# Two graph layers on eight cores: the low halves share their buffers with the raw units, and seven raw units can be under way

## The chip, the cores and the metric

The kernel runs on the 8 cores of one Trainium2 chip, each core with the same program on its own eighth of the nodes; the cores exchange nothing. The metric is the device time of the slowest core in microseconds (us). The cores 0 to 3 are on one die, 4 to 7 on the other.

## What is computed

`adj` is a dense 10000 x 10000 matrix of numbers from 0 to 1, `x` and the item features are 10000 x 128. Cut to what matters, the reference is

```python
h   = item_feat @ W_item.T + b_item
x1  = layernorm(x + relu(adj @ h + x @ W_user.T + b_user))
msg = x1 @ W + B
w   = where(adj < 1, exp(-(1/adj - 1)**2 / 0.5), 0)
out = layernorm(x1 + w @ msg)
```

The second layer needs `msg` of all nodes, so every core computes the first layer for all 10000 nodes and reads the whole of `adj` (400 MB in float32) for it; the second layer is computed for the core's own 1250 rows of `w` alone.

## The kernel before

The nodes are rolled so that a core's own 1250 come last. The contraction over the 10000 nodes is cut into 79 **tiles** of up to 128 rows, the output into 9 **blocks**: eight of 1024 columns and one of 558. A **unit** is what one load brings: two tiles of one block (128 partitions x 2048 elements, 1 MB) in blocks 0 to 7, three tiles of the narrow block 8, or one **own unit**, one tile of the core's own 1250 columns (128 x 1250, 625 KB). `Plan.place_units` puts the 79 own units between the others: 6 in block 0, 64 in blocks 1 to 7, 9 in block 8. There are 436 units in all, and every engine works through them in this one order, unit x after unit x - 1.

A unit goes through four engines:

- **SP** (the function `sync`, L481) issues the load of unit x into `raw[x % RAW]`, with RAW = 4. Before it SP waits until `low_ready` has reached x - 3, that is until the low half of unit x - 4, the former owner of the buffer, is made. SP's queue also holds the loads of the item features (`load_items`, L460, in block 0) and of `x_blk` (L474, once a block, which waits for the block before to be added up), each in its place between the units.
- **ACT** (L605) waits for the load and rounds the unit to `high[x % HALVES]`, HALVES = 3, in the matmul's format fp32r. Before it ACT waits until PE has multiplied unit x - 3.
- **DVE** (L768) subtracts: `low = raw - high`, into one of three buffers `low[x % HALVES]`, and increments `low_ready`.
- **PE** runs three passes over the unit: high by the features' high half (L818), high by their low half (L822), low by their high half (L827), 12 matmuls of 512 columns for a unit of two tiles. The last one increments `multiplied`. The passes add up in the PSUM banks `stream` (or `first_own` and `both_own` for an own unit).

Between the units stands the other work, at steps that `Plan.place_stages` lists: the features (block 0: items loaded, PE's L796, DVE's bias L630, ACT and DVE's split, and SP's next item load waits for PE's product), the messages of a finished block (ACT L553, DVE L681, PE's turns L874 and products L885, DVE's statistics), and for each own unit the weights: DVE masks them out of `raw` (L763) just ahead of that unit's subtraction, ACT and DVE take logarithm, exponentials and square (L582 to L598, L752), and PE applies them to a message (L862) later (54 of the 79 applies stand in blocks 1 to 7). Twelve tiles of weights that come too early are stored to DRAM by POOL and loaded again at the end (L491) into the raw buffers.

Of the kernel before, what the change touches and what calls it, by code (L numbers as in the profile page):

```python
# [191 lines left out]
def two_graph_layers(nc, adj, x_t, item_t, w_item_t, w_user_t, w_msg, b_item, b_user, b_msg, out):  # L192
    F32, F32R = mybir.dt.float32, mybir.dt.float32r
# [5 lines left out]
    P, BANK, OWN, WIDE = pl.P, pl.BANK, pl.OWN, pl.WIDE  # L199
# [3 lines left out]
    OWN_TILES = len(pl.own_tiles)  # L203
    EPS = 1e-5
    TINY = 2.0 ** -60
    RAW, HALVES, WBUFS, MSGS, ITEMS = 4, 3, 3, 16, 3
    SLOT = 2 * WIDE
    LAST = BLOCKS - 1
    assert pl.groups_first <= ITEMS
# [4 lines left out]
    with ctx:  # L214
        def sb(name, shape, dtype=F32):
            return ctx.enter_context(nc.sbuf_tensor(name, shape, dtype))
# [4 lines left out]
        def sem(name):  # L221
            return ctx.enter_context(nc.semaphore(name))

        feat_high = sb("feat_high", [P, TILES, D], F32R)
        feat_low = sb("feat_low", [P, TILES, D], F32R)
        raw = [sb(f"raw{i}", [P, SLOT]) for i in range(RAW)]
        high = [sb(f"high{i}", [P, SLOT], F32R) for i in range(HALVES)]
        low = [sb(f"low{i}", [P, SLOT], F32R) for i in range(HALVES)]
        weights = [sb(f"weights{i}", [P, OWN]) for i in range(WBUFS)]
        msg = sb("msg", [P, MSGS, D])  # L230
        y = sb("y", [D, OWN])
# [66 lines left out]
        low_ready = sem("low_ready")  # L298
        multiplied = sem("multiplied")
# [45 lines left out]
        def f32(ap):  # L345
            return ap.bitcast(F32)

        def width(x):
            b = pl.units[x][0]
            return OWN if b is None else pl.WIDTH[b]  # L350

        def area(x):

            tiles = pl.units[x][1]
            return TILE[tiles[0]], len(tiles) * width(x)

        def pieces(x):

            b = pl.units[x][0]
            if b is None:  # L360
                return [(sums_own(1, j), at, wide) for j, (at, wide, _) in enumerate(pl.OWN_PARTS)]
            return [(stream[j][:, 0:wide], at, wide) for _, j, at, wide, _ in pl.chunks[2 * b:2 * b + 2]]

        def adj_of(x):
            rows, cols = area(x)
            at = pl.offset[x]
            return adj[at:at + rows * cols].rearrange("(p n) -> p n", p=rows)
# [49 lines left out]
        def runs(tiles):  # L417

            found = []
            for i, t in enumerate(tiles):  # L420
                if found and found[-1][0] == TILE[t]:
                    found[-1][2] = i + 1
                else:
                    found.append([TILE[t], i, i + 1])
            return found
# [19 lines left out]
        def group(o):  # L445
            g = pl.groups[o]
            return range(g * TB, min((g + 1) * TB, TILES))
# [4 lines left out]
        @block.sync  # L452
        def _(sync):

            def load_items(o):
                if o >= ITEMS:
                    sync.wait_ge(feat_product, o - ITEMS + 1)
                cols = sum(TILE[t] for t in group(o))
                at = pl.TILE_AT[group(o)[0]]
                sync.dma_start(item[o % ITEMS][:, 0:cols], item_t[:, at:at + cols]).then_inc(items_loaded[o % ITEMS], 16)  # L460

            for x in range(UNITS):
                if x < pl.groups_first:
                    load_items(x)
                for o in pl.stage("item_load", x):
                    load_items(o)
                for b in pl.stage("x_load", x):
                    if b == LAST:
                        sync.wait_ge(feat_low_ready, GROUPS)
                        sync.dma_start(x_last, x_t[:, pl.BLOCK_AT[b]:pl.BLOCK_AT[b] + pl.WIDTH[b]]).then_inc(x_last_loaded, 16)  # L470
                    else:
                        if b > 0:
                            sync.wait_ge(y_ready, 2 * b)
                        sync.dma_start(x_blk[:, 0:WIDE], x_t[:, pl.BLOCK_AT[b]:pl.BLOCK_AT[b] + WIDE]).then_inc(x_loaded, 16)  # L474
                for _ in pl.stage("own_x_load", x):
                    sync.wait_ge(y_ready, 2 * LAST)
                    sync.dma_start(x_blk[:], x_t[:, pl.OTHERS:N]).then_inc(x_own_loaded, 16)
                if x >= RAW:
                    sync.wait_ge(low_ready, x - RAW + 1)
                rows, cols = area(x)  # L480
                sync.dma_start(raw[x % RAW][0:rows, 0:cols], adj_of(x)).then_inc(raw_loaded[x % RAW], 16)  # L481

            for slot in range(WBUFS):
                sync.wait_ge(weights_stored[slot], stores_of_slot[slot] * 16)
            for k, t in enumerate(pl.STORED):
                i = load_of[t]
                if k >= RAW:
                    sync.wait_ge(applied, apply_of[pl.STORED[k - RAW]] + 1)
                else:
                    sync.wait_ge(low_ready, i - RAW + 1)  # L490
                sync.dma_start(raw[i % RAW][0:TILE[t], 0:OWN], w_dram[k, 0:TILE[t], :]).then_inc(raw_loaded[i % RAW], 16)  # L491

            stores = 0
            for j, (_, _, held) in enumerate(pl.OWN_PARTS):
                sync.wait_ge(out_ready, j + 1)
                for rows, first, end in runs(held):
                    place = held[first] - pl.FIRST_OWN
                    at = pl.TILE_AT[held[first]] - pl.OTHERS
                    count = end - first
                    sync.dma_start(out[at:at + rows * count, :].rearrange("(t p) d -> p t d", p=rows),  # L500
                                   res[0:rows, place:place + count, :]).then_inc(out_stored, 16)
                    stores += 1
            sync.wait_ge(out_stored, stores * 16)
# [114 lines left out]
        def _(dve):  # L618
# [51 lines left out]
            for x in range(pl.LAST_X):  # L670
# [94 lines left out]
                if x < UNITS:  # L765
                    rows, cols = area(x)
                    dve.wait_ge(high_ready, x + 1)
                    nc.vector.tensor_tensor(low[x % HALVES][0:rows, 0:cols], raw[x % RAW][0:rows, 0:cols],  # L768
                                            f32(high[x % HALVES][0:rows, 0:cols]), ALU.subtract).then_inc(low_ready, 1)

            dve.wait_ge(applied, TILES)
# [14 lines left out]
        def _(pe):  # L786
# [17 lines left out]
            for x in range(pl.LAST_X):  # L804
                if x < UNITS:
                    b, tiles = pl.units[x]
                    rows, wide_all = TILE[tiles[0]], width(x)
                    starts = x == (pl.first_own_unit if b is None else pl.block_start[b])
                    stops = x == (pl.last_own_unit if b is None else pl.block_end[b])
                    move_high, move_low = high[x % HALVES], low[x % HALVES]  # L810
                    pe.wait_ge(high_ready, x + 1)
                    if x <= pl.block_end[0]:
                        pe.wait_ge(feat_low_ready, max(group_of[t] for t in tiles) + 1)
                    for i, t in enumerate(tiles):
                        for j, (acc, at, wide) in enumerate(pieces(x)):
                            if b is not None and b > 0 and starts and i == 0:
                                pe.wait_ge(sums_out, 2 * (b - 1) + j + 1)
                            nc.tensor.matmul(acc, feat_high[0:rows, t, :], move_high[0:rows, i * wide_all + at:i * wide_all + at + wide],  # L818
                                             start=starts and i == 0, stop=False, skip_group_check=b is None)
                    for i, t in enumerate(tiles):  # L820
                        for acc, at, wide in pieces(x):
                            nc.tensor.matmul(acc, feat_low[0:rows, t, :], move_high[0:rows, i * wide_all + at:i * wide_all + at + wide],  # L822
                                             start=False, stop=False, skip_group_check=b is None)
                    pe.wait_ge(low_ready, x + 1)
                    for i, t in enumerate(tiles):
                        for acc, at, wide in pieces(x):
                            last = nc.tensor.matmul(acc, feat_high[0:rows, t, :], move_low[0:rows, i * wide_all + at:i * wide_all + at + wide],  # L827
                                                    start=False, stop=stops and i == len(tiles) - 1, skip_group_check=b is None)
                    last.then_inc(multiplied, 1)
# [17 lines left out]
                for t in pl.stage("apply", x):  # L847
                    i = apply_of[t]
# [106 lines left out]
```

## Time and profile before

| | |
|---|---|
| median of 3 runs | 1488.99 us (1487.04 to 1489.5) |
| the profiled execution's own time | 1496.89 us |
| its span on core 3, the slowest | 1494.6 us (the eight cores: 1478.7 to 1494.6) |
| PE busy | 1372.9 us, 92% |
| DVE busy | 1143.6 us, 77% |
| ACT busy | 1072.8 us, 72% |
| DMA | 428.58 MB, mean 287 GB/s |

All sums below are made against the profiled execution, whose own time is 2.3 us above its span and 7.9 us above the median. PE's busy time has modelled ends: matmuls overlap in the pipeline, so the interval from one start to the next, not the mean duration, is what one costs when nothing is waited for. Instructions overlap across engines, so a share of 92% beside 77% says little by itself; what an engine waited for, and in which stretch, says more.

### The profile page before, as it was taken

How to read it: one execution, taken by the hardware profiler on the slowest of the kernel's cores; microseconds unless marked ns; L12 is line 12 of the kernel's file. 1: busy time of each engine (PE TensorE's matmuls, PEld its weight loads, DVE VectorE, ACT ScalarE, POOL GpSimd, SP SyncE). 2: the span in 40 equal slices, each digit the busy share in tenths (PEclk: the TensorE clock that was granted, in tenths of full speed). 3: DMA queues.
4: the chain of work that ended last, by engine and by line, in shares of the span. 5: the costliest groups of instructions: out<-in, count | busy, mean ns of one | idle time of the engine just before them, and what ended most of it. 6: DMA issues, size and time to landing. Idle time of an engine off the chain costs nothing.

```text
span 1494.6 us, 14945 instructions; the slowest of 8 cores (1478.7 to 1494.6 us)
## 1 busy us (share of the span) xinstructions
PE 1372.9 (92%) x5920; PEld 1043.1 (70%) x5920; DVE 1143.6 (77%) x998; ACT 1072.8 (72%) x796; POOL 9.0 (1%) x22
## 2 busy tenths in 40 slices
PE   4659898999999999999999999999999999999987
PEld 4547666777777767776777677777776777677874
DVE  2437876977797788777888798878877898788763
ACT  2236765777777778778888788878777887788941
POOL 0000000000000000000000000000000000000000
PEclk9878999999999999999999999999999999999998
DMA  6558989899989999998999899989998989887763
GB/s 169 186 185 287 315 276 315 306 325 301 305 295 316 286 308 314 313 305 294 328 308 318 297 326 316 322 276 326 303 322 283 326 299 332 288 301 248 228 225 96
DMA packets 72168, 428.58 MB, mean 287 GB/s; under 512 B 8113, under 2 KB 10387, under 8 KB 33443
## 3 DMA queue, kind: packets, MB, share of 16 engines
q1 hardware_dynamic: 69171, 418.27, 83.6%
q0 software_dynamic: 2064, 9.04, 1.6%
q8 instruction: 46, 0.75, 0.2%
q10 hardware_dynamic: 864, 0.33, 0.2%
q14 instruction: 23, 0.19, 0.1%
HBM read 419.61 MB, written 8.00 MB: 286 GB/s over the span
## 4 chain that ended last, share of the span: by engine, by line
DMA 45%; DVE 21%; ACT 16%; PE 11%; issue 7%; SPq 0%; DVEq 0%; ACTq 0%
DMA raw<-adj 43%; DVE low L768 15%; ACT high L605 11%; PE second_own L862 2%; PE stream L818 2%; ACT weights L598 2%; PE stream L827 2%; PE stream L822 2%; DVE weights L763 2%; DVE weights L752 2%; DMA x_own<-item_t 1%; ACT weights L594 1%; ACT weights L590 1%; ACT weights L582 1%; PE both_own L862 1%
## 5 line engine op out<-in xcount | busy, mean ns | idle before, releaser
L768 DVE TENSOR_TENSOR low<-raw,high 128x2048 fp32r<-128x2048 f32 (+5 forms) x436 | 886.0, 2043 | 289.4 <-ACT high L605 288.4
L605 ACT ACTIVATE high<-raw 128x2048 fp32r<-128x2048 f32 (+5 forms) x436 | 742.4, 1713 | 345.4 <-DMA raw<-adj 329.7
L818 PE MATMUL stream<-high,feat_high 128*128 128x512 f32 (+5 forms) x1422 | 398.4, 402 | 55.8 <-ACT high L605 47.4
L827 PE MATMUL stream<-low,feat_high 128*128 128x512 f32 (+5 forms) x1422 | 384.5, 392 | 19.4 <-DVE low L768 18.7
L822 PE MATMUL stream<-high,feat_low 128*128 128x512 f32 (+5 forms) x1422 | 373.5, 385 | 0.0
L818 PEld LDWEIGHTS stream<-high,feat_high 128*128 128x128 f32 (+3 forms) x1422 | 257.3, 192 | 126.1 <-ACT high L605 77.8
L827 PEld LDWEIGHTS stream<-low,feat_high 128*128 128x128 f32 (+3 forms) x1422 | 255.7, 191 | 103.7 <-DVE low L768 58.3
L822 PEld LDWEIGHTS stream<-high,feat_low 128*128 128x128 f32 (+3 forms) x1422 | 263.9, 191 | 53.8
L862 PE MATMUL second_own<-weights,msg 128*128 128x512 f32 (+1 forms) x268 | 126.2, 593 | 0.0
L763 DVE SCALAR_TENSOR_TENSOR weights<-raw 128x1250 f32<-128x1250 f32 (+2 forms) x76 | 110.5, 1454 | 0.9 <-PE both_own L862 0.9
L598 ACT ACTIVATE weights<-weights 128x1250 f32<-128x1250 f32 (+2 forms) x79 | 97.5, 1235 | 1.0 <-DVE weights L763 0.7
L594 ACT ACTIVATE weights<-weights 128x1250 f32<-128x1250 f32 (+2 forms) x79 | 97.6, 1236 | 0.0
L862 PEld LDWEIGHTS second_own<-weights,msg 128*128 128x128 f32 (+1 forms) x268 | 47.0, 190 | 35.2 <-issue 32.0
L827 PE MATMUL first_own<-low,feat_high 128*128 128x512 f32 (+3 forms) x158 | 54.1, 424 | 17.1 <-DVE low L768 17.0
L752 DVE SCALAR_TENSOR_TENSOR weights<-weights 128x1250 f32<-128x1250 f32 (+2 forms) x40 | 58.1, 1453 | 0.0
L585 ACT ACTIVATE weights<-weights 128x1250 f32<-128x1250 f32 (+2 forms) x40 | 49.4, 1235 | 8.5 <-DVE weights L752 8.4
L818 PE MATMUL first_own<-high,feat_high 128*128 128x512 f32 (+3 forms) x158 | 52.6, 414 | 0.0
L822 PE MATMUL first_own<-high,feat_low 128*128 128x512 f32 (+3 forms) x158 | 50.2, 399 | 0.0
L590 ACT ACTIVATE weights<-weights 128x1250 f32<-128x1250 f32 (+2 forms) x39 | 48.1, 1235 | 0.0
L582 ACT ACTIVATE weights<-weights 128x1250 f32<-128x1250 f32 (+2 forms) x39 | 48.1, 1235 | 0.0
L862 PEld LDWEIGHTS both_own<-weights,msg 128*128 128x128 f32 (+1 forms) x134 | 25.5, 190 | 32.0 <-issue 32.0
L827 PEld LDWEIGHTS first_own<-low,feat_high 128*128 128x128 f32 (+3 forms) x158 | 23.6, 189 | 30.7 <-DVE low L768 28.8
(116 smaller groups left out, 549.9 us busy)
## 6 DMA issues: line engine op xcount, KB each, us to landing
raw<-adj SPq DMA_DIRECT2D x288, 1024.0 KB
raw<-adj SPq DMA_DIRECT2D x73, 625.0 KB
raw<-adj SPq DMA_DIRECT2D x24, 837.0 KB
raw<-adj SPq DMA_DIRECT2D x16, 896.0 KB
early_weights<-weights POOLq DMA_DIRECT2D x9, 625.0 KB, 9.4
raw<-early_weights SPq DMA_DIRECT2D x9, 625.0 KB
x_blk<-x_t SPq DMA_DIRECT2D x8, 512.0 KB, 7.7
raw<-adj SPq DMA_DIRECT2D x8, 512.0 KB
```

What stands on the lines that cost most here:

```text
L582: nc.scalar.activation(w, w, ACT.Exp, scale=-2.0).then_inc(weighted, 1)
L590: nc.scalar.activation(w, w, ACT.Square, bias=-1.0).then_inc(act_squared, 1)
L594: nc.scalar.activation(w, w, ACT.Exp, scale=-1.0).then_inc(inverted, 1)
L598: nc.scalar.activation(w, w, ACT.Ln, bias=TINY).then_inc(logged, 1)
L605: nc.scalar.activation(high[x % HALVES][0:rows, 0:cols], raw[x % RAW][0:rows, 0:cols], ACT.Copy).then_inc(high_ready, 1)
L752: nc.vector.scalar_tensor_tensor(w, w, 2.0, w, ALU.subtract, ALU.mult).then_inc(dve_squared, 1)
L763: nc.vector.scalar_tensor_tensor(w, r, 1.0, r, ALU.is_lt, ALU.mult).then_inc(masked, 1)
L768: nc.vector.tensor_tensor(low[x % HALVES][0:rows, 0:cols], raw[x % RAW][0:rows, 0:cols], f32(high[x % HALVES][0:rows, 0:cols]), ALU.subtra ...
L818: nc.tensor.matmul(acc, feat_high[0:rows, t, :], move_high[0:rows, i * wide_all + at:i * wide_all + at + wide], start=starts and i == 0, s ...
L822: nc.tensor.matmul(acc, feat_low[0:rows, t, :], move_high[0:rows, i * wide_all + at:i * wide_all + at + wide], start=False, stop=False, sk ...
L827: last = nc.tensor.matmul(acc, feat_high[0:rows, t, :], move_low[0:rows, i * wide_all + at:i * wide_all + at + wide], start=False, stop=st ...
L862: last = nc.tensor.matmul(sums_own(2, j), message(t), w[0:TILE[t], at:at + wide], start=i == 0 and j < 2, stop=i == TILES - 1, skip_group_ ...
```

## The change

The three `low` buffers as memory of their own go. There are seven raw buffers, laid out first in SBUF, and seven tensors `low0` to `low6` at the same addresses; DVE's subtraction now writes the low half of unit x over raw unit x. A raw buffer is therefore free only when PE has run the last pass over it: SP's wait on `low_ready` of the unit that held the buffer becomes a wait on `multiplied` of that unit, seven units back instead of four. The buffers take the same memory as before (4 raw and 3 low of 8 KB a partition). The mask of an own unit is still read from `raw` before the subtraction, in DVE's own order. ACT's rule (three high halves) is untouched, and so is the order of the instructions on every engine. The waits with which the stored weights come back at the end (L490, L491) change in the same way, and the first seven of the twelve loads find a buffer without waiting for an apply, not the first four.

```diff
-    RAW, HALVES, WBUFS, MSGS, ITEMS = 4, 3, 3, 16, 3
+    RAW, HALVES, WBUFS, MSGS, ITEMS = 7, 3, 3, 16, 3
...
+        raw_at = -(-nc.sbuf_base // 32) * 32
+        raw = [sb(f"raw{i}", [P, SLOT]) for i in range(RAW)]
+        low = [nc.alloc_sbuf_tensor_at(f"low{i}", [P, SLOT], F32R, offset=raw_at + i * SLOT * 4) for i in range(RAW)]
         feat_high = sb("feat_high", [P, TILES, D], F32R)
         feat_low = sb("feat_low", [P, TILES, D], F32R)
-        raw = [sb(f"raw{i}", [P, SLOT]) for i in range(RAW)]
         high = [sb(f"high{i}", [P, SLOT], F32R) for i in range(HALVES)]
-        low = [sb(f"low{i}", [P, SLOT], F32R) for i in range(HALVES)]
...
                 if x >= RAW:
-                    sync.wait_ge(low_ready, x - RAW + 1)
+                    sync.wait_ge(multiplied, x - RAW + 1)
                 rows, cols = area(x)
                 sync.dma_start(raw[x % RAW][0:rows, 0:cols], adj_of(x)).then_inc(raw_loaded[x % RAW], 16)
...
                 else:
-                    sync.wait_ge(low_ready, i - RAW + 1)
+                    sync.wait_ge(multiplied, i - RAW + 1)
...
-                    nc.vector.tensor_tensor(low[x % HALVES][0:rows, 0:cols], raw[x % RAW][0:rows, 0:cols],
+                    nc.vector.tensor_tensor(low[x % RAW][0:rows, 0:cols], raw[x % RAW][0:rows, 0:cols],
...
-                    move_high, move_low = high[x % HALVES], low[x % HALVES]
+                    move_high, move_low = high[x % HALVES], low[x % RAW]
```

## Rows read from the trace of the kernel before

**Rows 1.** The page's chain that ended last: shares of the span by engine.
```profile
DMA 45%; DVE 21%; ACT 16%; PE 11%; issue 7%; SPq 0%; DVEq 0%; ACTq 0%
```

**Rows 2.** The chain in order of time, one lap in block 3: start, us, what.
```profile
563.10 10.22 DMA raw<-adj
...
573.34 1.93 ACT high L605
...
575.29 2.30 DVE low L768
...
577.61 6.71 DMA raw<-adj
```

**Rows 3.** Waits, blocks 1 to 7 (228.4:1321.4): us in total, times, longest.
```profile
ACT high L605 <- DMA raw<-adj: 232.8, 162, 5.4
...
ACT high L605 <- PE stream L827: 7.5, 5, 3.6
```

**Rows 4.** Busy time of stretches: window, its us, the engines, PEclk, DMA share, GB/s.
```profile
13.60:149.40 135.80, 93.98 (x379) 75.88 (x380) 70.49 (x52) 56.94 (x44) 1.21 (x2) 0.84 0.63 211
149.40:228.40 79.00, 70.03 (x307) 52.02 (x305) 59.43 (x41) 51.59 (x38) 1.12 (x2) 1.00 0.91 298
...
228.40:1321.40 1093.00, 1053.70 (x4406) 791.57 (x4406) 894.22 (x697) 853.19 (x611) 4.30 (x8) 1.00 0.91 308
```

**Rows 5.** SP's own waits in the first part of block 0 (13.6:149.4).
```profile
SPq L460 <- PE second_own L796: 70.1, 7, 17.0
SPq L460 <- PE spare L796: 42.3, 7, 13.1
```

**Rows 6.** SP's own waits in blocks 1 to 7 (228.4:1321.4).
```profile
SPq L481 <- DVE low L768: 970.2, 351, 6.1
```

**Rows 7.** PE in order of time, block 4: start, us, matmuls.
```profile
846.15 1.07 PE L818 MATMUL stream<-high,feat_high 128*128 128x512 f32 x4
...
847.97 1.07 PE L827 MATMUL stream<-low,feat_high 128*128 128x512 f32 x4
848.87 1.07 PE L818 MATMUL stream<-high,feat_high 128*128 128x512 f32 x4
...
854.34 0.63 PE L818 MATMUL first_own<-high,feat_high 128*128 128x512 f32 x2
...
856.07 1.88 PE L862 MATMUL second_own<-weights,msg 128*128 128x512 f32 x4
```

**Rows 8.** DVE in order of time, the subtraction of the unit in rows 7.
```profile
843.79 2.29 DVE L768 TENSOR_TENSOR low<-raw,high 128x2048 fp32r<-128x2048 f32 x1 [0.64 <-ACT high L605]
```

**Rows 9.** Groups by shape, whole span: count, busy us, mean ns, idle before.
```profile
L763 DVE SCALAR_TENSOR_TENSOR weights<-raw 128x1250 f32<-128x1250 f32 x73 | 106.1, 1454 | 0.9 <-PE both_own L862 0.9
...
L752 DVE SCALAR_TENSOR_TENSOR weights<-weights 128x1250 f32<-128x1250 f32 x36 | 52.3, 1453 | 0.0
```

**Rows 10.** Twenty-microsecond stretches of block 4, same columns as rows 4.
```profile
739.30:759.30 20.00, 20.00 (x89) 15.79 (x90) 18.52 (x26) 16.50 (x14) 0.00 (x0) 1.00 0.89 293
...
779.30:799.30 20.00, 19.58 (x86) 15.44 (x85) 17.59 (x10) 15.84 (x11) 0.00 (x0) 1.00 0.98 338
...
839.30:856.50 17.20, 16.79 (x73) 12.95 (x72) 14.54 (x9) 11.85 (x10) 0.00 (x0) 1.00 0.79 273
```

**Rows 11.** One stretch of block 0, cores 4 and 5 of the eight.
```profile
150.00:187.00 37.00, 30.92 (x134) 22.87 (x133) 28.62 (x23) 23.98 (x18) 0.58 (x1) 0.95 0.97 319
...
150.00:187.00 37.00, 32.52 (x138) 25.80 (x139) 26.96 (x18) 24.41 (x18) 1.11 (x2) 0.91 0.97 281
```

**Rows 12.** Waits in block 8 (1321:1437).
```profile
ACT high L605 <- DMA raw<-adj: 5.5, 3, 2.6
```

**Rows 13.** PE in order of time at the end: two applies, one behind the other.
```profile
1448.80 1.88 PE L862 MATMUL second_own<-raw,msg 128*128 128x512 f32 x4
...
1450.90 1.88 PE L862 MATMUL second_own<-raw,msg 128*128 128x512 f32 x4
```

**Rows 14.** The page's costliest groups: PE's first pass, with its count.
```profile
L818 PE MATMUL stream<-high,feat_high 128*128 128x512 f32 (+5 forms) x1422 | 398.4, 402 | 55.8 <-ACT high L605 47.4
```

## The prediction

> **What bounds the kernel now.** I begin with the chain of work that ended last. Transfers hold 45% of it, DVE 21%, ACT 16%, PE only 11% [rows 1], although PE is busy 92% of the span. Followed in order of time, the chain is one lap over and over: a load, ACT's rounding, DVE's subtraction, and at once the next load into the same buffer [rows 2]. This lap took 563.10 to 577.61 = 14.5 us. Four buffers share it, so it can bring one unit in 14.5 / 4 = 3.6 us; blocks 1 to 7 need 1093.0 / 351 = 3.11 us for a unit on average (the 351 is the number of SP's waits, one for each load [rows 6]). A lap that takes longer than 12.4 us therefore sets the pace, and here one does.
>
> The waits of blocks 1 to 7 say the same from both ends: ACT waited 232.8 us, 162 times, for a load, and SP waited 970.2 of 1093 us for a low half [rows 3, 6]. So SP always has a load to issue and no buffer for it. PE was ACT's reason to wait for 7.5 us only [rows 3].
>
> Beside that, two resources are near their end. In blocks 1 to 7 PE is busy 1053.7 of 1093.0 us at clock 1.00, which is the 2.4 GHz level, and the DMA engines are busy 0.91 at 308 GB/s [rows 4]. Their load is uneven: 0.98 and 338 GB/s in one 20 us stretch, 0.79 and 273 GB/s in the last 17 us of the same block [rows 10], where units of one tile stand: four of those hold little more than half the bytes of four full units. The reader should see an early load limited by buffers, with transfers close behind as the next limit and PE behind those.
>
> **The change part by part.**
>
> *Buffers.* SP may be seven units ahead, not four, but the buffer is released by PE's last pass and not by DVE. For one unit the subtraction ended at 843.79 + 2.29 = 846.08 [rows 8], PE's third pass over it began at 847.97 and the next unit's first pass at 848.87 [rows 7]: the release comes some 2.9 us later, about one unit. Of three more buffers two are left. The lap of rows 2 becomes 14.5 + 2.9 = 17.4 us over seven buffers, 2.5 us a unit, below the 3.11 that are needed; to bind again at 3.11 it would have to last 21.8 us. ACT can be at most three units ahead of PE, so even when PE is furthest behind, SP has four units of loads to run. I take this limit as gone in blocks 1 to 7; what is late next is the transfers themselves.
>
> *Transfers flat out.* Blocks 1 to 7 move 308 x 1093.0 = 336.6 MB on core 3. How fast that goes without pauses no row shows for all cores at once in these blocks. From below: the stretch of block 0 in which the cores caught up had shares of 0.96 to 0.98 on all eight, and 281 to 319 GB/s, the ends shown in [rows 11]; the mean of the eight is 303. At 303 these blocks take 1111 us, 18 more than now. From above: 338 GB/s [rows 10] gives 996 us, 97 less. I take the middle of 303 and 335, 319 GB/s, since a core's fullest stretch is also one in which its neighbours may have been pausing: 336.6 MB / 319 = 1055 us, **38 us less**.
>
> The Trainium skill's page HBM Reference, section Specifications (TRN2), says that the two cores of a pair share about 716 GB/s, some 358 each. By it the transfers would need an estimated 940 us and PE would bind instead; no row here reaches 358.
>
> *PE's floor there.* Twelve matmuls of a full unit take 848.87 - 846.15 = 2.72 us when nothing is missing [rows 7], 0.227 each. A block has 3 x 1422 / 9 = 474 [rows 14], so seven blocks have 3318, 752 us. 64 own units at 856.07 - 854.34 = 1.73 us [rows 7] are 111, and 54 applies at 1450.90 - 1448.80 = 2.10 us [rows 13] are 113. That is 976 us without the small products; the modelled busy time, 1053.7 [rows 4], bounds it from above. The 1055 of the transfers stands at the upper end of this, so the forecast doesn't need a faster PE.
>
> *Writing in place.* DVE's subtraction reads and writes the same addresses now. DVE already does this in L752, at 1453 ns, and the same operation on the same shape into another buffer, L763, takes 1454 ns [rows 9]: 0. If it cost a tenth of 2.29 us, 351 times would be 80 us on a DVE that is busy 894 of 1093 [rows 4]; that would eat part of the slack, not all of it. No instruction is added, and SP issues as many loads in the same order.
>
> *Block 0.* Until 149.4 DMA is at 0.63 [rows 4] and SP waits 112.4 us for PE's feature products before it may load the next items [rows 5]. These loads stand in SP's queue ahead of the units, so more buffers are no use: 0, with 3 us to either side for loads that now queue ahead of an item. From 149.4 to 228.4 it is 0.91 and 298 GB/s as later [rows 4], in the very stretch that gave the 303: 79.0 x (1 - 298 / 303) = 1.3 us less, at 319 5.2 less. I take **2 us less**.
>
> *Once a block* SP meets the load of `x_blk`, which waits until the block before has been added up, five units earlier in DVE's order. With seven buffers SP comes there sooner and waits, with up to five units in flight; before it had four. No loss, and in the forecast no gain.
>
> *Block 8 and the end.* ACT waited for loads 5.5 us in block 8 [rows 12]: at most 5 us less, taken as 0, as its units are small and the weights' work fills ACT. At the end PE runs the applies back to back [rows 13]; that seven of twelve stored tiles may be fetched early changes nothing while PE is behind: 0.
>
> *Sum.* -38 - 2 = -40. The profiled execution took 1496.9 us, so 1457; it was 7.9 above the median of the runs, so **1449 us**.
>
> **The rivals.**
>
> *PE binds (1426).* If the transfers run at 330 or more flat out, they need 1020 us at most, and PE decides, somewhere between 976 and 1054; I put it at 1030, as PE was 20.00 of 20.00 us busy in one stretch already [rows 10]. 63 less than now: 1489 - 63 = 1426. For it: 338 GB/s at 0.98. Against it: the 303 of rows 11. The 358 of the Trainium skill's HBM Reference would lead here.
>
> *Only half arrives (1469).* The lap is shortened less than I reckon: where PE falls behind with applies it holds raw buffers up to three units longer, and the wait at `x_blk` halts SP in every block. Then the dips at the block ends stay and half the gain goes: -20. For it: the release really is later, and the dips are where PE also does own units and applies.
>
> *Nothing to gain from deeper loads (1489).* All cores together already get what the memory gives: 306 to 310 GB/s flat out against the 308 of now. ACT would wait as long, only with seven units queued.
>
> *The other side: slower (1507).* One mechanism, in blocks 1 to 7: eight cores that never pause slow each other's packets, as in rows 11, where a share of 0.97 moved 303 GB/s while 0.91 moves 308 later. It decides from the point where the flat-out rate is below 308. At 303 it costs 18 us. Against it: within these blocks the fuller stretches are the faster ones, 338 at 0.98, 273 at 0.79 [rows 10].
>
> **How the numbers follow.** The forecast, transfers flat out at about 319 GB/s, gets 0.50, its own range 1435 to 1464 (323.5 to 314.5 GB/s; near 319 one GB/s is worth 3.3 us). PE binding gets 0.15, half the gain 0.18, nothing 0.09, slower 0.08. About 0.2%, 3 us, is what a measurement of this kernel can tell from no change: faster 0.83, same 0.09, slower 0.08. The predicted time is the first case's, 1449. The range reaches down to 1425, where PE binds, and up to 1484, which takes in the half gain and the lower bound of block 0 and leaves out the last two cases and the fringe of PE's, some 2 in 10.
>
> **What the profile after would show.** If the steps are right: the chain's laps of load, ACT and DVE break up, and PE's share of it grows; in blocks 1 to 7 SP waits for PE (L818 to L827's last pass) and ACT's 232.8 us of waiting for loads shrink to under 120; the DMA share rises to 0.95 or more at 315 to 325 GB/s, the dips at the block ends go, and a block takes some 150.7 us (1055 / 7) where it took 156.1 (1093.0 / 7). DVE's subtraction stays at 2.29 us. Until 149 us nothing moves, and block 8 keeps its 116 us (1321 to 1437). It is wrong if the share rises to 0.97 and the rate does not (the rival of nothing, or the slower one), if PE's waits vanish altogether (the rival in which PE binds), or if the subtraction got dearer.

## The result and the profile after

The changed kernel took 1436.32 us (median of 4 runs, 1434.69 to 1440.26) against 1488.01 us for the kernel before beside it: a ratio of 0.9661 [0.9633, 0.9689], 52 us less. The forecast was 1449, its range 1425 to 1484. The profiled execution took 1434.69 us, with a span of 1432.9 us on core 4.

The three stretches of [rows 4] and the two behind them, now on core 4 (window, its us, busy us of PE, PEld, DVE, ACT, POOL, then PE's clock, DMA share, GB/s), and below them two stretches of block 4:

```profile
13.60:149.40 135.80, 96.74 (x389) 77.91 (x390) 72.00 (x53) 59.91 (x46) 1.21 (x2) 0.84 0.63 216
149.40:228.60 79.20, 68.80 (x290) 51.58 (x290) 57.41 (x41) 48.29 (x36) 1.12 (x2) 0.96 0.99 302
228.60:1263.30 1034.70, 1019.46 (x4402) 796.19 (x4401) 890.55 (x698) 853.97 (x610) 4.31 (x8) 1.00 0.97 325
1263.30:1377.30 114.00, 108.78 (x646) 93.13 (x645) 100.08 (x127) 100.15 (x89) 1.60 (x3) 0.99 0.80 268
1377.30:1432.90 55.60, 44.75 (x191) 29.49 (x190) 20.06 (x78) 8.87 (x15) 0.00 (x0) 0.93 0.34 110
755.80:775.80 20.00, 20.00 (x86) 15.73 (x85) 17.39 (x9) 15.27 (x11) 0.00 (x0) 1.00 0.98 314
815.80:824.30 8.50, 8.50 (x39) 7.00 (x39) 8.50 (x7) 6.33 (x7) 0.00 (x0) 1.00 1.01 349
```

Blocks 1 to 7 went from 1093.0 to 1034.7 us, 58.3 less. Block 8 lost 2.4 (116.4 before, 114.0 now) and the end 1.2 (56.8, 55.6); block 0 took 214.8 us then and 215.0 now. That is 61.7 us of the spans, 1494.6 to 1432.9. Against the medians it is 52, because the profiled execution of before lay 7.9 us above its median and that of after 1.6 below. The last row is the end of block 4: where the loads fell to 273 GB/s [rows 10], they now run at 349.

Waits of blocks 1 to 7 (us in total, times, longest), those of [rows 3]:

```profile
ACT high L607 <- DMA raw<-adj: 117.6, 97, 4.6
ACT high L607 <- PE stream L829: 59.9, 56, 2.4
```

SP's own waits there, which answer to [rows 6]:

```profile
SPq L483 <- PE stream L829: 763.5, 286, 4.6
SPq L483 <- PE both_own L829: 118.7, 57, 3.5
SPq L476 <- DVE y L683: 28.3, 7, 5.4
```

SP still spends its time in a wait for a buffer, on PE's last pass now. That alone says little: a queue that is always full looks the same. What tells is the DMA share beside it, 0.97 where it was 0.91, and ACT's waiting for loads, halved from 232.8 to 117.6 us.

The page's chain that ended last, by engine [rows 1]:

```profile
PE 70%; DMA 18%; DVE 5%; ACT 4%; issue 3%; SPq 0%; DVEq 0%; ACTq 0%
```

Read alone, this row says that PE has become the bound. The experiments ask whether that is so.

DVE's subtraction by shape, in the columns of [rows 9], the full units alone:

```profile
L770 DVE TENSOR_TENSOR low<-raw,high 128x2048 fp32r<-128x2048 f32 x288 | 656.9, 2289 | 188.9 <-ACT high L607 188.5
```

And the stretch of block 0 of [rows 11], again cores 4 and 5:

```profile
150.00:187.00 37.00, 30.86 (x130) 23.29 (x129) 27.96 (x22) 22.02 (x17) 0.58 (x1) 0.92 0.98 328
...
150.00:187.00 37.00, 32.71 (x143) 24.09 (x144) 27.99 (x18) 25.16 (x19) 1.11 (x2) 1.00 1.00 291
```

Writing in place costs nothing: 2289 ns on average, 2290 before. In the stretch of block 0 the shares rose from 0.97 to 0.98 and 1.00, but one core got 328 GB/s and the other 291.

### The profile page after: what moved, and what is told of

It is laid out like the page before. It is cut to its first block, busy times and chain, and to the rows that moved or that the text cites. A ratio compares the mean times of both kernels' runs of the same rounds, so it can differ in the third digit from the quotient of the medians.

```text
span 1432.9 us, 14945 instructions; the slowest of 8 cores (1410.0 to 1432.9 us)
## 1 busy us (share of the span) xinstructions
PE 1340.6 (94%) x5920; PEld 1050.1 (73%) x5920; DVE 1141.0 (80%) x998; ACT 1073.0 (75%) x796; POOL 9.1 (1%) x22
## 4 chain that ended last, share of the span: by engine, by line
PE 70%; DMA 18%; DVE 5%; ACT 4%; issue 3%; SPq 0%; DVEq 0%; ACTq 0%
PE stream L829 16%; PE stream L820 16%; DMA raw<-adj 16%; PE stream L824 16%; PE second_own L864 8%; ACT high L607 3%; DVE low L770 3%; PE first_own L829 2%; PE both_own L864 2%; PE first_own L824 2%; PE first_own L820 2%; DMA x_own<-item_t 1%; DVE weights L765 1%; PE spare L887 1%; PE stream L843 1%
## 5 line engine op out<-in xcount | busy, mean ns | idle before, releaser
L829 PE MATMUL stream<-low,feat_high 128*128 128x512 f32 (+5 forms) x1422 | 375.6, 386 | 10.1 <-DVE low L770 9.8
L829 PEld LDWEIGHTS stream<-low,feat_high 128*128 128x128 f32 (+3 forms) x1422 | 259.9, 190 | 74.2 <-DVE low L770 24.7
L829 PE MATMUL first_own<-low,feat_high 128*128 128x512 f32 (+3 forms) x158 | 51.2, 405 | 7.1 <-DVE low L770 6.8
L864 PE MATMUL both_own<-weights,msg 128*128 128x226 f32 (+1 forms) x134 | 36.5, 354 | 0.0
```

The source lines that it names most:

```text
L864: last = nc.tensor.matmul(sums_own(2, j), message(t), w[0:TILE[t], at:at + wide], start=i == 0 and j < 2, stop=i == TILES - 1, skip_group_ ...
```

## The experiments

**The theory**: with four buffers the lap set the pace; with seven the transfers do, flat out at some 325 GB/s. Rivals: the place of the low half or the later release brings the gain, not the number; PE binds, either before or now; SP's wait at `x_blk` eats part of it.

### How many buffers

The changed kernel with one number altered:

```diff
-    RAW, HALVES, WBUFS, MSGS, ITEMS = 7, 3, 3, 16, 3
+    RAW, HALVES, WBUFS, MSGS, ITEMS = 4, 3, 3, 16, 3
```

(and 5, and 6). Four:

> The changed kernel with four raw buffers, not seven; low halves are still written over them and the buffer is still released by PE. Theory of the lap (the pace is the lap of one buffer divided by their number, until transfers or PE bind): the lap of before, 4 x 3.11 = 12.4 us, gets some 2.9 us longer by the later release, 15.3 / 4 = 3.8 us a unit if loads took as long as before, 3.05 if they got as short as an undisturbed load (about 5.1 us): slower than before, 1530 to 1650 us. Rival of the place (the gain comes from the new layout in SBUF or from writing in place, not from the number): about 1436 us, as with seven.

Five:

> The same with five. Lap: 15.3 / 5 = 3.07 us a unit, about what before needs (3.11): 1465 to 1488 us, 0 to 1.5% faster than before. Place: 1436 us.

Six:

> The same with six. Lap: 15.3 / 6 = 2.55 us, no longer the limit on average, only where the load is uneven: 1438 to 1452 us, most of the gain of seven. Place: 1436 us. If each buffer gave an equal share of the gain (no limit reached yet): halfway between the run with five and 1436.

Four in place took 1566.21 us (one run; 1488.41 before). Five took 1471.65, ratio 0.9891 [0.9873, 0.9909]. Six took 1438.81, ratio 0.9676 [0.9646, 0.9706]. Blocks 1 to 7 of each, in the columns of [rows 4], with four:

```profile
230.00:1387.60 1157.60, 1079.34 (x4410) 789.14 (x4411) 896.13 (x697) 856.33 (x610) 4.30 (x8) 0.99 0.85 291
```

with five:

```profile
225.70:1300.00 1074.30, 1044.66 (x4415) 795.49 (x4414) 892.75 (x697) 855.15 (x611) 4.30 (x8) 1.00 0.92 314
```

and with six:

```profile
223.80:1267.10 1043.30, 1026.96 (x4406) 794.95 (x4405) 891.88 (x698) 855.60 (x611) 4.30 (x8) 1.00 0.96 322
```

With seven it is 0.97 and 325 (each the slowest core; the seven ran in another comparison). The number of units under way makes the gain; writing in place and releasing late cost, alone, 78 us. The steps shrink, 83 us for the fifth buffer (1157.6 to 1074.3), 31 for the sixth, 9 for the seventh, whose worth in the whole time lies inside the intervals. In the blocks it isn't shown either: as a mean of the eight cores they took 1036.4 us with six, and with seven 1031.7 in the first comparison and 1039.1 when the changed kernel ran again.

The late release was overpriced: a lap of four is 4 x 1157.6 / 351 = 13.2 us, against 12.5 before, 0.7 longer on average and not 2.9. The traces tell why, from the full units of 128 rows in blocks 1 to 7 of all cores. SP issues the next load into a buffer 2.1 us after the subtraction's end where it was 0.4 before, so the release comes 1.7 us later. And a load takes 6.9 us from issue to landing, 0.8 less than the 7.7 of before. With five, six and seven buffers it takes 8.1, 9.5 and 11.0 us: the more loads are under way, the longer each one takes.

### Was PE, or is PE, the bound?

In both kernels PE's second pass (high by the features' low half) is left out for the units of the blocks, a third of PE's long work:

```diff
-                    for i, t in enumerate(tiles):
+                    for i, t in enumerate(tiles if b is None else []):
```

> The kernel before without PE's second pass (high by the features' low half) over the units of the blocks; own units keep it. That takes some 0.9 us of 2.72 off each full unit on PE, 330 us over the run. Lap: PE is not what before waits for, so the time hardly moves, 1465 to 1490 us. Rival (PE was the limit already, at 96% busy in blocks 1 to 7): over 60 us faster, below 1430.

> The changed kernel without PE's second pass over the units of the blocks (own units keep it). Theory of two limits that lie close together (transfers flat out in the early blocks, PE at 144.7 us a block in the later ones): PE's limit goes and the transfers stay, 1395 to 1425 us, a block at 143 to 147 us and DMA at 0.98 or more, ACT no longer waits for PE. If transfers alone bind: no change, 1430 to 1440. If PE alone binds: over 60 us faster.

Before: 1481.72 us, 6.7 less than 1488.41 beside it (one run). Its blocks 1 to 7:

```profile
219.60:1305.50 1085.90, 867.20 (x3299) 583.74 (x3299) 892.59 (x697) 851.73 (x611) 4.30 (x8) 0.98 0.91 310
```

After: 1442.62 us (one run), 3.4% below the 1493.93 beside it, as is the changed kernel with all its work. Its blocks 1 to 7, and its chain that ended last:

```profile
220.60:1268.50 1047.90, 861.09 (x3296) 587.80 (x3294) 888.60 (x696) 853.08 (x610) 4.30 (x8) 0.97 0.98 321
...
DMA 46%; DVE 21%; PE 15%; ACT 11%; issue 6%; SPq 0%; DVEq 0%; ACTq 0%
```

PE busy 861 of 1048 us, DMA share 0.98, and not a microsecond won: the run with the later `x_blk` loads, in the same comparison and with all of PE's work, took 1048.3 us for these blocks. I had expected 1395 to 1425, two close limits, and a gain where PE's gives way. That fell: the transfers set the time of the changed kernel, in spite of the 70% of its chain. Without that PE work the chain is one of transfers again. A blemish: the lighter PE was granted less clock, 0.946 on average over the span against 0.98. But an engine busy 861 us at that clock has room to spare.

The opposite cut leaves the kernel before as it is and loads half of each unit of blocks 1 to 7:

```diff
-                sync.dma_start(raw[x % RAW][0:rows, 0:cols], adj_of(x)).then_inc(raw_loaded[x % RAW], 16)
+                part = cols if x < pl.block_start[1] or pl.units[x][0] in (None, LAST) else cols // 2
+                sync.dma_start(raw[x % RAW][0:rows, 0:part], adj_of(x)[:, 0:part]).then_inc(raw_loaded[x % RAW], 16)
```

> The kernel before with half of each unit loaded in blocks 1 to 7 (the other half keeps what an earlier unit left there); ACT, DVE and PE do all their work. Lap and transfers both stop binding: what is left is PE with what ACT and DVE make it wait, 144 to 147 us a block, 1400 to 1420 us. If ACT and DVE, not the loads, were what made PE wait in before: it stays above 1450.

It took 1412.82 us (one run), 81 less than 1493.93, with four buffers and all of PE's work. Blocks 1 to 7:

```profile
226.70:1239.00 1012.30, 1008.81 (x4401) 800.11 (x4400) 891.33 (x697) 852.08 (x610) 4.30 (x8) 1.00 0.71 192
```

and what ACT waited for there:

```profile
ACT high L606 <- PE stream L828: 139.3, 137, 3.0
```

Here PE does bind, and so its floor is seen: 1012 us, 144.6 a block. The changed kernel's 1034.7 stands 22 us above it. So the order of the limits is loads by four buffers (1093), transfers flat out (1035), PE (1012). The last two lie close: on core 7 of the changed kernel blocks 5, 6 and 7 took 144.7 us each, as blocks 5 and 6 did with half the loads, so there PE was at its floor. The lighter PE shows that lifting this floor alone wins nothing for the whole.

### The wait at x_blk

The load of `x_blk` is put five units further back in SP's queue:

```diff
-            put("x_load", self.block_end[b - 1] + 8, b)
+            put("x_load", self.block_end[b - 1] + 13, b)
...
-        put("own_x_load", self.block_end[last - 1] + 8, 0)
+        put("own_x_load", self.block_end[last - 1] + 13, 0)
```

> The changed kernel with the loads of x_blk five units later in SP's order, so that SP need not wait for the sums of the block before (28 us in 7 waits after the change). Theory: up to five units are under way at that wait, so it costs nothing: within 4 us of the changed kernel. Rival of the half gain (the wait halts the loads once a block): 10 to 20 us faster than the changed kernel.

1441.75 us, ratio 0.9647 [0.9624, 0.967], no measurable difference from the changed kernel's 0.9661 [0.9633, 0.9689], although SP's 28.3 us at L476 are gone. SP's halt cost nothing while other loads were in flight.

### Block 0: the item loads

Until 149 us the transfers stand at 0.63, before and after, since SP waits for PE's feature products ahead of the next item loads [rows 5]. Those loads are moved three units later in its queue, so that fewer units stand behind the wait:

```diff
-            for stage, d in dict(item_load=9, features=6, feat_bias=2, feat_high=1, feat_low=1).items():
+            for stage, d in dict(item_load=6, features=6, feat_bias=2, feat_high=1, feat_low=1).items():
```

> The changed kernel with the loads of the item features three units later in SP's order (six units ahead of their use, not nine). In block 0 SP waits 120 us for feature products that PE makes only after units whose loads stand behind that wait; with seven buffers the units can go first. If this is what holds block 0 (DMA 0.63 until 149 us): 15 to 40 us faster than the changed kernel, 1396 to 1421 us, all of it in block 0. If not: no change.

1419.5 us, ratio 0.9502 [0.9471, 0.9533], some 24 us below the changed kernel by the ratios. The first part of block 0 and blocks 1 to 7 on core 1:

```profile
13.60:149.40 135.80, 114.97 (x522) 86.97 (x523) 101.22 (x75) 82.88 (x62) 1.79 (x3) 1.00 0.98 304
194.20:1242.80 1048.60, 1026.99 (x4407) 797.23 (x4406) 891.39 (x698) 854.90 (x611) 4.30 (x8) 1.00 0.97 320
```

The share is 0.98 where it was 0.63, and block 0 ends at 194 us instead of 229. Blocks 1 to 7 took 1048.6 us at 320 GB/s. The profile after has 1034.7 at 325, but the run with the later `x_blk` loads, in the same comparison, has 1048.3 at 321. So none of the gain is shown to be lost there: the same blocks of the changed kernel itself took 1034.7 us in one comparison and 1042.9 in another.

### Full rows

The loads of one tile size were slow. Going by when each load landed (all cores, blocks 1 to 7 of the changed kernel), the units of 112 rows follow each other at some 220 to 230 GB/s, those of 128 rows at some 325 to 337. They come from the 558 rows of the other cores' nodes that fill no whole 1024: four tiles of 112 rows and one of 110. One number in `rest_tiles` makes them four of 128 and one of 46 (the own rows are cut as before):

```diff
-            size = -(-rest // count // 16) * 16
+            size = 128
             return [size] * (count - 1) + [rest - size * (count - 1)]
```

This was run on the changed kernel, beside that kernel unaltered, together with the later item loads, and on the kernel before:

> The changed kernel unaltered, on the same chip as the next three, so that they can be compared with it. 1432 to 1442 us, ratio to before 0.963 to 0.969.

> The changed kernel with the five tiles of 112 and 110 rows made four of 128 and one of 46; the work is the same. After the change the loads of the units of 112 rows land 4.2 us apart for 0.92 MB (218 GB/s) while those of 128 rows land 3.1 us apart for 1.05 MB (337 GB/s), so the short tiles cost some 3.3 us of transfers a block. If transfers flat out still bind most blocks after the change: a block of some 148 us goes to about 145, 10 to 22 us faster than the changed kernel. If PE binds them: no change, within 4 us.

> Both: tiles of 128 rows and item features loaded three units later. If the two limits are separate (block 0 by its queue order, the other blocks by transfers) the gains add: 24 us of the later items and 10 to 22 of the rows, 1392 to 1412 us on a chip where the changed kernel takes 1436. If transfers in block 0 become the limit as well, rather more than the sum; if PE binds, only the 24.

> The kernel before with the tiles of 128 rows. Lap: the lap of two or three units a block gets shorter by some 1 to 1.5 us, a quarter of it for each of the four units under way: 3 to 12 us faster than before. If transfers flat out were what bound the kernel before: 20 us or more.

The changed kernel again had 0.9672 [0.9646, 0.9698]. With full rows it had 0.9637 [0.9609, 0.9665], some 5 us less where I expected 10 to 22, and the intervals overlap. On the kernel before the edit gave 1.0021 [1.0004, 1.0038], where I expected 3 to 12 us less. Both missed for the same reason. Blocks 1 to 7 did get shorter, by 11 us (1039.1 to 1028.4, mean of the eight cores) and by 10 (1093.5 to 1083.7). That is 1.5 us a block, not the 3.3 I had reckoned with. The new tile of 46 rows takes part of it back: it lands 3.9 us after the load before it, with 0.19 MB (48 GB/s). And block 8 and the end got longer. With full rows on the changed kernel they are

```profile
1256.60:1373.70 117.10, 112.86 (x650) 97.33 (x648) 99.39 (x127) 99.18 (x87) 1.62 (x3) 0.99 0.79 268
1373.70:1438.90 65.20, 50.17 (x185) 32.50 (x185) 20.75 (x78) 10.11 (x16) 0.00 (x0) 0.81 0.26 80
```

against 114.0 and 55.6 us, and the clock of the end is 0.81 against 0.93. Two five-microsecond stretches of that end:

```profile
1370.00:1375.00 5.00, 1.28 (x5) 1.28 (x6) 5.00 (x4) 3.05 (x3) 0.00 (x0) 0.67 0.32 122
1375.00:1380.00 5.00, 5.00 (x29) 5.00 (x29) 1.13 (x2) 0.00 (x0) 0.00 (x0) 0.64 0.39 131
```

PE idles for 3.7 of 5 us and then runs part of the time at the 1.2 GHz level. The same happens a second time: PE stands idle for 4.1 us until 1386.9, and from 1385 to 1390 the clock is 0.54. The changed kernel's end has the first of these falls alone.

The plan and the trace show where the second comes from. With full rows block 8 has 28 units and not 29, 435 in all, so the edit did more than change the rows. DVE's messages of the own nodes (L746), in step 435, used to stand ahead of the last subtraction; now they stand behind the sums of the last block (L683). DVE waits 7.3 us there, and PE's first apply of the end starts 0.1 us after L746. Block 8 is also cut into columns of 384 and 174, not 336 and 222, and PE is busy 112.9 us in it and not 108.8. Full rows with the old order of these steps was not run.

Full rows and later item loads together gave 1413.31 us, 0.9462 [0.9439, 0.9485]: the fastest version here, ahead of both kernels. Its interval overlaps that of the later item loads alone.

## Why the prediction was right, and what in it was not

- **The bound, and its end: right.** The lap of four set the pace: PE a third lighter gave 6.7 us, half the loads 81, and with four, five, six and seven buffers blocks 1 to 7 need 1158, 1074, 1043 and 1035 us. The chain broke up, SP waits for PE's last pass, ACT's waiting came to 117.6 us, just under the 120 given.
- **What is late next: right.** The transfers, with PE close behind (1012, within the 976 to 1054 given). The rival in which PE binds (1426) fell in the light PE after the change. The runs came between it and the forecast, at 1436.3 just inside the forecast's own 1435 to 1464, because the transfers were faster than forecast, not because PE took over. The rival of nothing fell with the rate, which rose from 308 to 325 GB/s as the share rose.
- **The size: the failed step.** "I take the middle of 303 and 335, 319 GB/s" should have been 325: 336.6 MB / 325 = 1036, and 1034.7 was measured. The term was -38 and came to -58, a block 147.8 us and not 150.7. The upper end, 335, stands in no row; with the 338 of [rows 10] the middle would have been 320.5, which changes little. The lower end, 303, was read in one stretch of block 0 and taken for a flat-out rate in general. That stretch keeps this rate in the changed kernel (290 to 328 GB/s at shares of 0.98 to 1.00, mean of the eight cores 308), while blocks 1 to 7 reach 325. A better estimate stood in [rows 4]: 308 GB/s at a share of 0.91, carried to the 0.97 that the fullest rows show, is 328. That is hindsight, and no rule: the same step in block 0, from 298 at 0.91 to 0.99, gives 324, and 302 was measured.
- **Block 0: -2, measured +0.2.** From 149 to 229 us the share rose from 0.91 to 0.99 and the rate only from 298 to 302: here, and only here, the mechanism of the slower rival is seen. Until 149 us nothing moved, as said.
- **Block 8 and the end: 0 and 0, measured -2.4 and -1.2**, inside the bound of 5.
- **In place: 0, right.** 2289 ns for a full unit, as against 2.29 us [rows 8].
- **The release 2.9 us later: right for one unit, too dear as a price with four buffers**, where it came 1.7 us later and the lap grew by 0.7. With seven it comes 3.4 later and the lap of a full unit takes 20.8 us, not 17.4, under the 21.8 at which it would bind. But a lap is as long as its queue makes it, here 11.0 us a load, so this doesn't show that the limit is gone; the runs with five, six and seven buffers do.
- **The wait at `x_blk`: no loss, right**, shown by moving it. Half of the gain was not lost there.
- **The 358 GB/s** a core of the Trainium skill's HBM Reference, Specifications (TRN2), was not reached as an average: 325 flat out with all eight cores loading. By that page the transfers would have taken an estimated 940 us, under PE's floor of 1012; the measurement decides, and it puts them above.

By the spans the sum missed by 22 us (-61.7 for -40), 20 of them in that one term. The medians show 12.7 (1436.3 for 1449), because the profiled execution of before lay 7.9 us above its median and that of after 1.6 below. That the forecast looks nearer by the medians is luck.

## What to carry to other kernels

If loads are in a lap with a few buffers, price the lap over the buffers first, and then the next limit: a deeper queue ends at the transfers' flat-out rate, here from six buffers on. Estimate that rate from the stretch that will be affected, carried from its own DMA share to a full one, not from another stretch that happens to be full; here that was 1% off in blocks 1 to 7 and 7% too high in block 0, so keep a range. A chain that is 70% PE and a PE busy 98% do not prove that PE binds: take work from it and see. And set a stretch beside one of the same comparison: the same blocks of the same kernel took 1034.7 us in one and 1042.9 in another.

## What the hardware showed that I had not expected

- The rate at a full DMA share isn't one number: 0.97 brought 325 GB/s in blocks 1 to 7, 0.98 to 1.00 brought 308 between 150 and 187 us, and within block 4 a share of 0.98 brought 314 in the stretch from 755.8 us. Why the stretch of block 0 is slow is open, and so is what sets the flat-out rate: no run separates a core's own DMA engines from the memory that the cores share.
- Units of 112 rows land at two thirds of the rate of units of 128 rows, 220 to 230 against some 325 to 337 GB/s. With tiles of 128 rows in the same places the rate was some 335 to 355. The full unit just ahead of the 112 rows is late as well, 5.0 us after the load before it and 3.0 with full rows. Which property of the 112 rows does it was not tried.
- Less PE work lowered PE's granted clock: 0.946 on average with a third of the long passes left out, against 0.98.
